# A token model's state-space scan: seven of sixteen dt*x*B products formed token-major and transposed into PSUM

**Profile.** One profiled execution on the slowest core, in us unless ns is written; L12 is line 12 of the kernel. 1 busy time (PEld: TensorE's weight loads), 2 busy tenths in 40 slices (PEclk: granted clock), 3 DMA queues, 4 the chain that ended last, 5 costly groups with the idle time before them and its releaser, 6 DMA issues.

```text
span 490.2 us, 4301 instructions
## 1 busy us (share of the span) xinstructions
PE 316.6 (65%) x1152; PEld 168.7 (34%) x1152; DVE 354.0 (72%) x623; ACT 185.1 (38%) x240; POOL 280.1 (57%) x192
## 2 busy tenths in 40 slices
PE   0298633888579684796847966585400699999900
PEld 0154310233133231232312423243400488778700
DVE  6678679999989999999999997959680122221125
ACT  1025585318329183292832930035110132233101
POOL 6769406857468665686656864333777034554432
PEclk9999875889789999999999998799555699999975
DMA  4404489006920059200693000002110233343044
GB/s 99 95 11 188 203 270 387 34 0 228 371 92 0 0 199 388 105 0 1 192 389 110 0 0 0 3 30 72 55 44 30 54 109 100 107 127 101 16 126 136
DMA packets 37817, 54.81 MB, mean 112 GB/s; under 512 B 7282, under 2 KB 17067, under 8 KB 37542
## 3 DMA queue, kind: packets, MB, share of 16 engines
q1 hardware_dynamic: 34982, 50.03, 30.1%
q0 software_dynamic: 2816, 4.57, 3.3%
HBM read 45.00 MB, written 10.82 MB: 114 GB/s over the span
## 4 chain that ended last, share of the span: by engine, by line
DVE 35%; PE 25%; issue 18%; ACT 9%; DMA 6%; POOL 3%; SPq 2%; DVEq 1%; ACTq 0%; POOLq 0%; PEldq 0%
PE ps L1028 23%; DVE h_ring L946 17%; DVE ps L939 4%; ACT a_ring L632 4%; POOL x_rows L471 2%; DMA big<-in_W 2%; DVE du L924 1%; SPq L336 1%; DVE tok L772 1%; DMA a_ring<-y_tok 1%; DVE h_ring L1015 1%; DVE hT L828 1%; ACT L589 1%; DMA cols<-in_ln_b 1%; DVE ps L822 1%
## 5 line engine op out<-in xcount | busy, mean ns | idle before, releaser
L454 POOL TENSOR_TENSOR g_ring<-h_ring,big 128x1024 f32<-128x1024 f32 x64 | 155.5, 2433 | 108.9 <-DVE h_ring L946 80.8
L946 DVE TENSOR_TENSOR_SCAN h_ring<-a_ring,ps 128x1024 f32 (+1 forms) x64 | 143.8, 2273 | 5.7 <-issue 5.6
L1028 PE MATMUL ps<-g_ring,ident 128*128 128x512 f32 x256 | 131.7, 642 | 0.8 <-POOL g_ring L454 0.8
L1028 PE MATMUL ps<-split,sel 96*128 96x512 bf16 (+1 forms) x160 | 53.4, 403 | 74.8 <-DVE h_ring L946 71.4
L632 ACT ACTIVATE a_ring<-dt,negA 128x1024 f32<-128x1024 f32 (+1 forms) x64 | 70.8, 1142 | 66.9 <-DVE h_ring L946 42.8
L939 DVE TENSOR_TENSOR ps<-du,ps 128x1024 f32<-128x1024 f32 x64 | 75.6, 1215 | 5.8 <-PE ps L1028 5.5
L1028 PE MATMUL ps<-big 128*128 128x128 f32 (+1 forms) x448 | 75.4, 326 | 3.0 <-ACT big L668 1.0
L1028 PEld LDWEIGHTS ps<-g_ring,ident 128*128 128x128 f32 x256 | 52.6, 206 | 51.3 <-issue 42.7
L483 POOL DMA_INDIRECT y_tok<-big,dest_i x40 | 38.8, 971 | 52.7 <-DVE big L998 42.1
L1028 PEld LDWEIGHTS ps<-big 128*128 128x128 f32 x448 | 59.7, 194 | 16.1 <-issue 5.5
L1028 PEld LDWEIGHTS ps<-split,sel 96*128 96x128 bf16 x160 | 11.4, 101 | 132.0 <-DVE h_ring L946 112.6
(11 more groups left out here) (164 smaller groups left out, 332.8 us busy)
## 6 DMA issues: line engine op xcount, KB each, us to landing
big<-c_dram SPq DMA_DIRECT2D x64, 512.0 KB, 10.0
big<-in_W SPq DMA_DIRECT2D x16, 256.0 KB, 3.1
x_rows<-big SPq DMA_DIRECT2D x1, 2600.0 KB, 9.6
big<-x_rows SPq DMA_DIRECT2D x8, 325.0 KB, 3.1
y_tok<-big SPq DMA_DIRECT2D x1, 2048.0 KB, 14.0
a_ring<-y_tok SPq DMA_DIRECT2D x8, 256.0 KB, 5.0
out<-h_ring SPq DMA_DIRECT2D x4, 256.0 KB, 2.5
y_tok<-big,dest_i POOLq DMA_INDIRECT x40
```

The lines of the kernel that those rows point to most:

```text
L454: v.tensor_tensor(g_ring[:, n % GU, :], h_ring[:, n % GU, :], big[:, n, :], ALU.mult)\
L946: v.tensor_tensor_scan(h_ring[:, i + r, :], a_ring[:, i + r, :], bank(2 * r, 2), 0.0, ALU.mult, ALU.add).then_inc(scanned, 1)
L1028: return v.matmul(out_ap, lhsT, rhs, start=start, stop=stop)
```

**Timings so far.**

| | before |
|---|---|
| time, median of three (lowest to highest) | 491.4 us (491.11 to 494.04) |
| profiled execution: its time, its span | 491.91 us, 490.2 us |
| VectorE busy | 354.0 us (72%) |
| TensorE matmul busy | 316.6 us (65%) |
| GpSimd busy | 280.1 us (57%) |
| ScalarE busy | 185.1 us (38%) |
| share of the chain that ended last: VectorE, TensorE, issue, ScalarE | 35%, 25%, 18%, 9% |

**Task.**

```python
for i in range(N_LAYERS):                      # 2 layers, 2 sequences of 1024 tokens, D = 128, N = 16 states
    A = -jnp.exp(A_log[i])
    Bm = h_in @ W_B[i] + b_B[i]
    Cm = h_in @ W_C[i] + b_C[i]
    dt = jax.nn.softplus(h_in @ W_dt[i] + b_dt[i])
    a = jnp.exp(dt[..., None] * A)
    u = (dt * h_in)[..., None] * Bm[:, :, None, :]
    _, h = jax.lax.associative_scan(_combine, (a, u), axis=1)   # h[t] = a[t]*h[t-1] + u[t]
    y = jnp.einsum('bln,bldn->bld', Cm, h) + D_skip[i] * h_in
    y = jax.nn.gelu(y, approximate=False)
    y = y @ W_mix[i] + b_mix[i]
    # layer norm, residual
```

**Modification.** In the seven states 3, 5, ..., 15 of each phase, dt*x*B is no longer made by VectorE. TensorE transposes du once a phase into token-major tiles (and the rows of B too, so that B of a token is a scalar of its partition); for each of these states ScalarE multiplies eight 128x128 tiles by that column of B, and TensorE transposes the eight results into the two PSUM banks from which VectorE scans. The other nine states go as before. C has 12 slots that are used in turn, which frees four slots of `big` for the token-major tiles; buffers of the router and the experts are moved within `big`. The hardware loops over units are unrolled, and some places in the tables move.

```diff
+    CR = NS - 4
+    TURNED = tuple(range(3, NS, 2))
+    SPREAD = [n for n in range(NS) if n not in TURNED]
+    NU = len(SPREAD)
...
+        btok = sb("btok", [P, 2, TPG, NSPLIT * NS])
...
+        token_u = [big[:, CR + i, :].rearrange("p (c d) -> p c d", d=D) for i in range(2)]
+        duT = big[:, CR + 3, :].rearrange("p (c d) -> p c d", d=D)
...
-        PE_PREP = (18, 19, 22, 23)
+        PE_PREP = (18, 19, 20, 21)
+        PE_TURN = (23, 27)
         ACT_POST = (4, 6, 8)
-        ACT_PREP = (12, 13, 15)
+        ACT_PREP = (12, 13, 14, 15)
         DVE_POST = (7, 8)
-        DVE_PREP = (11, 12, 14)
+        DVE_PREP = (11, 12, 13)
...
                 for k in range(NS // 2):
-                    if p > 0:
-                        sp.wait_ge(g_ready, H_RING + NS * (p - 1) + 2 * (k + 1))
+                    m = NS // 2 * p + k
+                    if m >= CR // 2:
+                        sp.wait_ge(g_ready, H_RING + 2 * (m - CR // 2 + 1))
+                    c = 2 * m % CR
...
+            def copy_btok(p):
+                act.wait_ge(btok_psum, p + 1)
+                v.activation(btok[:, p % 2, :, :].rearrange("p c n -> p (c n)"),
+                             two_banks(p)[:, 0:TPG * NSPLIT * NS], ACT.Copy).then_inc(btok_ready, 1)
+
+            def copy_duT(p):
+                act.wait_ge(duT_psum, p + 1)
+                act.wait_ge(zeroed, 16 * 2)
+                v.activation(duT[:, :, :].rearrange("p c d -> p (c d)"), two_banks(p), ACT.Copy).then_inc(duT_ready, 1)
+
+            def weigh_by_b(p, n):
+
+                k = turned_before(p, n)
+                act.wait_ge(duT_ready, p + 1)
+                act.wait_ge(btok_ready, p + 1)
+                if k >= 2:
+                    p2, n2 = divmod(k - 2, len(TURNED))
+                    act.wait_ge(b_ready, NS * p2 + TURNED[n2] + 1)
+                for c in range(NSPLIT * TPG):
+                    h, q = divmod(c, TPG)
+                    last = v.activation(token_u[k % 2][:, c, :], duT[:, c, :], ACT.Copy,
+                                        scale=btok[:, p % 2, q, NS * h + n:NS * h + n + 1])
+                last.then_inc(token_u_ready, 1)
...
+                for n in range(NS):
+                    act.wait_ge(scanned, NS * p + n + 1)
+                    v.activation(a_ring[:, n % GU, :], dt[:, p % 2, :], ACT.Exp,
+                                 scale=negA[:, p // NSEQ, n:n + 1]).then_inc(a_ready, 1)
+                    if n == 1:
+                        copy_duT(p)
+                    if n in TURNED:
+                        weigh_by_b(p, n)
+                    for piece in pieces.get(n, []):
+                        piece()
...
+                for n0 in range(0, NS, 2):
+                    for n in range(n0, n0 + 2):
+                        if n in SPREAD:
+                            dve.wait_ge(b_ready, NS * p + n + 1)
+                            v.tensor_tensor(bank(2 * (n % 2), 2), du[:, p % 2, :], bank(2 * (n % 2), 2), ALU.mult)\
+                                .then_inc(u_done, 1)
+                    for n in range(n0, n0 + 2):
+                        u = NS * p + n
+                        if n in SPREAD:
+                            dve.wait_ge(u_done, products_to(u))
+                        else:
+                            dve.wait_ge(b_ready, u + 1)
+                        dve.wait_ge(a_ready, u + 1)
+                        dve.wait_ge(g_ready, u + 1)
+                        v.tensor_tensor_scan(h_ring[:, n % GU, :], a_ring[:, n % GU, :], bank(2 * (n % 2), 2), 0.0,
+                                             ALU.mult, ALU.add).then_inc(scanned, 1)
+                        for piece in pieces.get(n, []):
+                            piece()
...
+            def turn_b(p):
+
+                pe.wait_ge(bc_ready, 2 * p + 1)
+                pe.wait_ge(relu_done, p + 1)
+                for q in range(TPG):
+                    last = v.transpose(two_banks(p)[:, q * NSPLIT * NS:(q + 1) * NSPLIT * NS],
+                                       bc[0:NSPLIT * NS, q * P:(q + 1) * P], ident[0:NSPLIT * NS, 0:NSPLIT * NS])
+                last.then_inc(btok_psum, 1)
+
+            def turn_du(p):
+
+                pe.wait_ge(btok_ready, p + 1)
+                pe.wait_ge(dt_ready, p + 1)
+                for c in range(NSPLIT * TPG):
+                    last = v.transpose(two_banks(p)[:, c * P:(c + 1) * P], du[:, p % 2, c * P:(c + 1) * P], ident[:, :])
+                last.then_inc(duT_psum, 1)
+
+            def turn_u(p, n):
+
+                pe.wait_ge(scanned, A_RING + NS * p + n - 1)
+                k = turned_before(p, n)
+                pe.wait_ge(token_u_ready, k + 1)
+                for c in range(NSPLIT * TPG):
+                    last = v.transpose(bank(2 * (n % 2), 2)[:, c * P:(c + 1) * P], token_u[k % 2][:, c, :], ident[:, :])
+                last.then_inc(b_ready, 1)
...
-                        spread_b(ahead // NS, ahead % NS, n % 2)
+                        if ahead % NS in TURNED:
+                            turn_u(ahead // NS, ahead % NS)
+                        else:
+                            spread_b(ahead // NS, ahead % NS, n % 2)
```

More of the change, by code:

```diff
@@ L156, in tower_kernel @@
         flat = big[:, :, :].rearrange("p a b -> p (a b)")
-        z2 = flat[:, 0:NT * (D + 2)].rearrange("p (j c) -> p j c", c=D + 2)
-        o0 = 3 * L
+        z2 = flat[:, 4 * L:4 * L + NT * (D + 2)].rearrange("p (j c) -> p j c", c=D + 2)
+        o0 = 0
         w1b = [flat[:, o0 + i * FF:o0 + (i + 1) * FF] for i in range(2)]
         w2b = [flat[:, o0 + (2 + i) * FF:o0 + (3 + i) * FF].rearrange("p (c d) -> p c d", d=D) for i in range(2)]
-        o1, XW = o0 + 4 * FF, ST * (D + 2)
+        o1, XW = 4 * L + NT * (D + 2), ST * (D + 2)
         xb = [flat[:, o1 + i * XW:o1 + (i + 1) * XW].rearrange("p (t c) -> p t c", c=D + 2) for i in range(2)]
@@ L214, in tower_kernel @@
         emb_in = [sem(f"emb_in{i}") for i in range(NSEQ)]
-        c_in = [sem(f"c_in{k}") for k in range(NS // 2)]
+        c_in = [sem(f"c_in{k}") for k in range(CR // 2)]
         w_in = [sem(f"w_in{i}") for i in range(2)]
@@ L218, in tower_kernel @@
         rows_out, outputs_free = sem("rows_out"), sem("outputs_free")
+        btok_psum, btok_ready = sem("btok_psum"), sem("btok_ready")
+        duT_psum, duT_ready, token_u_ready = sem("duT_psum"), sem("duT_ready"), sem("token_u_ready")
         got = [sem(f"got{g}") for g in range(NG)]
@@ L258, in tower_kernel, with products_to, turned_before @@
         logits_bank, count_bank = bank(4), bank(5)
[L260 to L276, removed]
+        def products_to(u):
+            p, n = divmod(u, NS)
+            return NU * p + sum(1 for m in SPREAD if m <= n)
+        def turned_before(p, n):
+            return len(TURNED) * p + TURNED.index(n)
         H_RING, A_RING, G_RING = GU, GU, GU
@@ L286, in tower_kernel @@
         PE_POST = (7, 7, 10, 10)
-        PE_PREP = (18, 19, 22, 23)
+        PE_PREP = (18, 19, 20, 21)
+        PE_TURN = (23, 27)
         ACT_POST = (4, 6, 8)
-        ACT_PREP = (12, 13, 15)
+        ACT_PREP = (12, 13, 14, 15)
         DVE_POST = (7, 8)
-        DVE_PREP = (11, 12, 14)
+        DVE_PREP = (11, 12, 13)
         PE_ROUTER = (21, 31, 31)
-        ACT_ROUTER = (14, 14)
+        ACT_ROUTER = (15, 15)
         DVE_ROUTER = (12, 12)
@@ L357, in _ @@
                 for k in range(NS // 2):
-                    if p > 0:
-                        sp.wait_ge(g_ready, H_RING + NS * (p - 1) + 2 * (k + 1))
+                    m = NS // 2 * p + k
+                    if m >= CR // 2:
+                        sp.wait_ge(g_ready, H_RING + 2 * (m - CR // 2 + 1))
+                    c = 2 * m % CR
                     for h in range(NSPLIT):
-                        sp.dma_start(big[:, 2 * k:2 * k + 2, h * HALF:(h + 1) * HALF],
+                        sp.dma_start(big[:, c:c + 2, h * HALF:(h + 1) * HALF],
                                      c_dram[p, h:h + 1, 2 * k:2 * k + 2, :].broadcast_to([P, 2, HALF]))\
-                            .then_inc(c_in[k], 16)
+                            .then_inc(c_in[m % (CR // 2)], 16)
             rows_v = x_rows.rearrange("(e t p) c -> p e t c", p=P, e=NE)
@@ L450, in product @@
                     if n % 2 == 0:
-                        pool.wait_ge(c_in[n // 2], 16 * NSPLIT * (p + 1))
+                        pool.wait_ge(c_in[u // 2 % (CR // 2)], 16 * NSPLIT * (u // CR + 1))
                     pool.wait_ge(scanned, A_RING + u + 1)
                     pool.wait_ge(y_added, u + 1)
-                    v.tensor_tensor(g_ring[:, n % GU, :], h_ring[:, n % GU, :], big[:, n, :], ALU.mult)\
+                    v.tensor_tensor(g_ring[:, n % GU, :], h_ring[:, n % GU, :], big[:, u % CR, :], ALU.mult)\
                         .then_inc(g_ready, 1)
@@ L625, in _ @@
                 copy_hT(g)
+            copy_btok(0)
             for p in range(NPH):
[L627 to L635, removed]
                 skip(p)
@@ L646, in _ @@
```

(18 more changed lines are left out.)

**Forecast.** VectorE paced the state loop before; ScalarE was to become longest at 56 us a phase. Savings of 7 us in the first phase and 3 x 2.5 us, 14.5 us off 491.4 us, gave 477 us, between 465 and 490.

**After the run.** Slower: a run takes 4.0% more time than it did.

The changed kernel took 512.4 us (median of four, 511.2 to 513.3) beside 492.7 us for the kernel before on the same chip: ratio 1.040, 95% interval 1.035 to 1.045. It is 20 us slower; the prediction was 477 us.

A forecast was written before the change was run, and what follows sets the result against it.

The forecast's parts named there:

- The gain: State loop: removing 28 of 64 products takes 28 x 1.2 = 34 us off VectorE, 8.4 us of a phase.
- The stall at GELU: ScalarE's 6.6 us wait for TensorE, formerly free, now delays state 5's scan: VectorE loses 4 to 5 us in three phases.
- the eight activations: Per turned state, ScalarE's eight 128x128 activations take about 3.1 us, 22 us a phase.
- the eight transposes: Per turned state, TensorE's eight transposes take 1.04 us in place of two spreads, about 5 us more a phase.
- the path: From ScalarE's GELU wait to state 5's scan: VectorE loses 4 to 5 us there in each of three phases.
- 58 to 60 us: The three phases with a GELU behind them take this instead of 62 us, saving 2 to 3 us each.
- the longest engine: ScalarE in a phase: 32.6 us plus about 23 us for activations and copies, 56 us; VectorE about 53 us.
- The slower case: Activations at 0.48 us, not overlapped: ScalarE 60 us, phases 65 us, about 500 us total; slower by over 1% had chance 0.10.
- Unrolled loops and 12 slots for C: Loops over units and C's buffer slots: said to cost nothing that could be read.

**Why the prediction was wrong.**

**Main cause: TensorE's program order put the mix and the variance of the phase before behind transposes that wait for ScalarE.** With these four pieces (two halves each of the mix and the variance) placed ahead of the transposes and nothing else changed, the kernel took 484.9 us instead of 512.4 us, a difference of 27.5 us, more than the whole loss of 20 us; it is then 1.8% faster than the kernel before (ratio 0.982, 0.978 to 0.987). The chain GELU, mix, squares, variance, root took 8.7 us of a phase before; in the changed kernel it takes 24.1 us, with the pieces ahead 14.1 us. VectorE, which waited 1.3 us in the second and third phase together before, waits 16.8 and 17.1 us there in the changed kernel, 14.2 and 15.0 us of it in this chain. From the first making of dt to the logits its waits grew from 11.4 to 55.5 us, 44 us more, against some 28 us saved by the products.

- **The gain was there, somewhat smaller than counted.** The prediction took 28 products of 1.2 us, 34 us, off VectorE. Its busy time fell by 30 us, the products alone from 75.6 to 43.5 us. In elapsed time a removed product is worth 1.0 us, not 1.2, because two products in a row overlap (2.24 us from the start of two to the scan behind them, 1.24 us for a single one): VectorE began the products of successive pairs of states 6.62 us apart before (90.88 and 97.50 us) and 5.62 us apart after (84.27 and 89.89 us). So 28 us were to be had, 6 us less than the sum had. The rest of its busy time grew a little: the last part of the split of B took 1.55 instead of 0.68 us in three phases.
- **The stall at GELU was foreseen, what follows it was not.** I expected VectorE to lose 4 to 5 us before the scan of state 5. It lost 4.83, 4.83 and 5.64 us. The place was right; that the size was too is partly luck, for the eight activations were put at 3.1 us and took 2.43, and the eight transposes were put at 1.04 us and took 1.94. The step that failed is the next one, the path: I followed ScalarE's program for one link and let the chain end at that scan, so that a phase lost 4 to 5 us and no more. The mix behind the transposes, the squares behind the mix, the activations of state 7 behind the squares and the variance behind their transposes are further links, and in the second and third phase they brought VectorE waits of 3.2 to 3.6 us before the product of state 6, 3.6 us before the scan of state 7 and 2.2 to 3.3 us at the norm. A phase was to take 58 to 60 us and took 70.8 and 73.1 us. Moving the four pieces does not bring it to 58 to 60 us either: it then takes 64.6 and 64.7 us, with waits of 8.8 and 8.9 us.
- **ScalarE was not full.** I put eight activations at 3.1 us, from four that took 1.65 us, and called ScalarE the longest engine at 56 us a phase. They took 2.43 us (68.1 us over 28), and ScalarE was busy 50.1 of the 73.1 us of the third phase, VectorE 55.6 us and TensorE 54.3 us. With one wide activation in place of the eight it was busy 35.4 us less, and the time fell by 15.7 us only, to 496.7 us (one run). The slower case that I named, 500 us with ScalarE overloaded, had the right sign and the wrong cause.
- **The moved tables were not priced at all.** In a kernel with no turned state and without the copies of B and du they cost 8.5 us (501.2 against 492.8 us). They put the making of dt and du behind a pair of scans instead of between its two, and VectorE's waits from the first making of dt to the logits grew from 11.3 to 19.2 us. Which of the moved entries does it, and how much of the 8.5 us stays when states are turned, was not tried.
- **Unrolled loops and 12 slots for C were called free, and are within the noise:** alone they took 492.8 us beside 492.3 us, ratio 1.000 (0.998 to 1.003).
- **More turned states did not make it slower by themselves.** With four in each phase, all behind the norm, the kernel took 485.55 us; without any 500.9 us; with seven, two of them ahead of the mix and the variance, 512.4 us; with seven and the mix and the variance ahead, 484.9 us.
- **The clock made the chain longer.** In the changed kernel TensorE did nothing from 210.8 to 216.7 us, and in the 5.3 us behind that its granted clock was 0.51, its lower level of 1.2 GHz; the same came again behind a gap of 3.5 us, before the transposes of state 7:

```profile
203.00:210.80 7.80, 7.04 (x24) 3.09 (x22) 7.76 (x5) 2.14 (x2) 6.87 (x3) 1.00 0.61 205
210.80:216.70 5.90, 0.00 (x0) 0.00 (x0) 3.08 (x2) 5.87 (x12) 4.65 (x2) 0.86 0.64 192
216.70:222.00 5.30, 5.23 (x13) 3.21 (x14) 2.29 (x1) 0.96 (x1) 0.00 (x0) 0.51 0.21 58
222.00:226.00 4.00, 3.94 (x11) 1.43 (x9) 1.71 (x2) 2.17 (x3) 2.35 (x1) 1.00 0.00 0
...
229.40:234.80 5.40, 5.34 (x13) 3.31 (x14) 2.29 (x1) 0.95 (x1) 0.00 (x0) 0.50 0.00 0
```

These are windows of the changed kernel: stretch, span, then busy time of TensorE's matmuls, its weight loads, VectorE, ScalarE and GpSimd, the granted clock, DMA share and GB/s. The eight transposes took 1.94 us at that clock and 1.07 us at the full one, the y sum behind them 3.57 instead of 1.88 us: 2.6 us that stand in the very chain in which all wait. The Trainium skill, page "TensorE: Matmul & The Clock Gate", section "HAM oscillation — how this bites in real kernels", says that idle gaps between bursts make TensorE begin the next burst at its lower clock; by that rule this trace agrees, with 0.51 behind a gap of 5.9 us. How much of the 27.5 us is the clock and how much the order was not separated by a run: with the pieces ahead the transposes of state 5 still took 1.94 us, behind a gap of 2.91 us, but those of state 7 took 1.04 us. An estimate from the rows: in the changed kernel the transposes of states 5 and 7, the y sum and the variance (3.62 instead of 1.88 us) took 5.2 us more in this phase than at the full clock, with the pieces ahead 1.5 us more (1.94 and 2.47 us instead of 1.04 and 1.88 us). So about 3.7 of the 10 us by which the chain became shorter are the clock, and the gaps changed with the order, from 5.9 and 3.5 us to 2.9 us and none.

**What to carry to other kernels.**

When work moves from one engine to two others, follow the order of each program from the first wait on to its end, not to the first instruction that is late: a piece that was ready can stand behind one that newly waits for the other engine. Put pieces whose input is ready, and for which another engine will wait, ahead of those that have to wait themselves; here that was worth 27.5 us. Places in a program that were tuned for one balance of the engines have to be priced again as part of a change; entries moved by a single state cost 8.5 us in a kernel that turned no state.

**What the runs showed of the hardware that I had not expected.**

- Activations of 128x128 with a per-partition scale follow one another at 2.34 us for eight in the chain, 0.29 us each, though each is shown with 0.388 us; the four from which I estimated took 1.65 us together, 0.41 us each. One activation over all 1024 columns took 1.14 us, so eight small ones cost about twice as much as one wide one.
- Eight transposes of 128x128 took 1.04 to 1.09 us among y sums, at a granted clock near 1.00, and 1.94 us behind a gap.
